# Gate logits of the first groups taken apart from their values, and five routing batches, in an attention kernel with top-2 experts

## The diff under test

- The gate logits of groups 0 to 3 (`AHEAD` = 4) come from small matmuls of their own (`gate_logits`, 16 columns and 8 columns), summed by VectorE into `logits`. Their values are made last, after those of groups 4 to 15 (`ORDER`).
- The routing batches are 2, 2, 3, 4 and 5 groups in place of 2, 3, 5 and 6.
- GpSimd does the third chain of normalising terms (tiles 16 to 31) behind the scatters of the first batch, and folds the value weights; ScalarE folds the query and key weights. The third part of x is loaded after those weights.
- ScalarE normalises group f + 3 behind the eviction of step f, no longer ahead of it.
- The steps of the expert weights' split move by some places in the loop.

```diff
-BATCHES = (2, 3, 5, 6)
+BATCHES = (2, 2, 3, 4, 5)
+AHEAD = BEND[1]
...
+        def gate_logits(pe, f):
+            pe.wait_ge(gw_split, 1)
+            pe.wait_ge(xt_lo, f + 1)
+            after(pe, logits_done, f - 1)
+            for t in range(GT):
+                tokens = slice(f * GW + t * P, f * GW + (t + 1) * P)
+                both_sums = ps_g(f)[:, t].rearrange("p h e -> p (h e)")
+                for k in range(KD):
+                    nc.tensor.matmul(both_sums, k_hi[:, k, tokens], gw_both[:, k, :], start=k == 0, stop=False,
+                                     skip_group_check=True)
+                for k in range(KD):
+                    mm = nc.tensor.matmul(both_sums[:, 0:E], k_lo[:, k, tokens], gw_both[:, k, 0:E], start=False,
+                                          stop=k == KD - 1, skip_group_check=True)
+            mm.then_inc(logits_ready, 1)
...
-                    load_x(sp, 2)
                     sp.dma_start(wq_sb[:], rows(wq)).then_inc(qk_in, 16)
                     sp.dma_start(wk_sb[:], rows(wk)).then_inc(qk_in, 16)
+                    load_x(sp, 2)
...
+                    less_first(nc.gpsimd, wv_f, wv_sb, 2).then_inc(v_folded, 1)
                     layer_norm_terms(pool, nc.gpsimd, Steps(pool, ln_steps[1]), 1)
...
+                    product(0)
+                    pe.wait_ge(pool_const, 6)
+                    xn_transposes(pe, 0)
+                    xn_transposes(pe, 1)
+                    gate_logits(pe, 0)
+                    gate_logits(pe, 1)
+                    product(1).then_inc(v_product, 1)
...
+            ORDER = list(range(AHEAD, NG)) + list(range(AHEAD))
+            RANKS = {BEND[b] + 1: b for b in range(2, len(BATCHES))}
...
-                layer_norm_terms(pool, nc.gpsimd, Steps(pool, ln_steps[2]), 2)
                 for b, end in enumerate(BEND):
                     if b == 1:
-                        pool.wait_ge(small_in, 16)
-                        pool.wait_ge(qk_in, 32)
-                        less_first(nc.gpsimd, wq_f, wq_sb, 0)
-                        less_first(nc.gpsimd, wk_f, wk_sb, 1).then_inc(qk_folded, 1)
-                        pool.wait_ge(qk_folded, 1)
+                        layer_norm_terms(pool, nc.gpsimd, Steps(pool, ln_steps[2]), 2)
+                    if b == 2:
+                        pool.wait_ge(qk_folded, 2)
...
+                ranks(0)
                 xn_transposes(pe, 2)
                 xn_transposes(pe, 3)
-                ranks(0)
-                for f in range(2, 2 * NG):
+                gate_logits(pe, 2)
+                gate_logits(pe, 3)
+
+                xn_transposes(pe, AHEAD)
+                pe.wait_ge(v_low, 1)
+                pe.wait_ge(logits_done, AHEAD)
+                ranks(1)
+                xn_transposes(pe, AHEAD + 1)
+                for f in range(AHEAD, NG + AHEAD + NG):
                     if f + 2 < NG:
                         xn_transposes(pe, f + 2)
+                    if f in RANKS:
+                        ranks(RANKS[f])
...
-                    if f < NG:
-                        values(f)
+                    if f - AHEAD < NG:
+                        values(f - AHEAD)
                     else:
...
-                for f in range(2, 2 * NG):
+                for f in range(AHEAD, NG + AHEAD + NG):
                     if f + 2 < NG:
                         xn_high(act, f + 2)
-                    if f + 3 < NG:
-                        normalise(act, f + 3)
...
-                    if f < NG:
-                        split_v(f)
+                    if f - AHEAD < NG:
+                        split_v(f - AHEAD)
                     else:
-                        split_k(f - NG)
...
+                        split_k(f - AHEAD - NG)
+                    if f + 3 < NG:
+                        normalise(act, f + 3)
```

More of the change, by code:

```diff
@@ L135, in build @@
         x_all = sb("x_all", [P, NT, D], F32, phase12, "right")
+        gw_both = sb("gw_both", [P, KD, 2 * E], F32R, phase12, "right")
         a_hi = sb("a_hi", [P, KD, D], F32R, phase12, "right")
@@ L176, in build @@
         ln_done = [sem(f"ln_done{n}") for n in range(len(XPARTS))]
-        stats_done, qk_folded = sem("stats_done"), sem("qk_folded")
+        stats_done, qk_folded, gw_split = sem("stats_done"), sem("qk_folded"), sem("gw_split")
+        logits_ready, logits_done = sem("logits_ready"), sem("logits_done")
         ew_in, ew0_in = [sem("ew_in0"), sem("ew_in1")], sem("ew0_in")
@@ L241, in layer_norm_terms, with ps_g @@
             unit.tensor_scalar(shift[:, tiles], g, -0.5, None, ALU.mult).then_inc(ln_done[part], 1)
+        ps_v = ps("ps_v", [P, 2, GT, BANK], phase12)
+        def ps_g(f):
+            return ps_v[:, f % 2, 0, 0:GT * 2 * E].rearrange("p (t h e) -> p t h e", t=GT, h=2)
+        def gate_logits(pe, f):
[12 more added lines that the diff above has]
+            mm.then_inc(logits_ready, 1)
         with nc.Block() as block:
@@ L258, in build @@
                 wk_sb = sb("wk_sb", [P, KD, D], F32, ph)
-                ps_b = ps("ps_b", [P, KD, D], ph)
+                ps_b = ps_a
                 v_in, o_in, qk_in, small_in, gate_in = map(sem, ("v_in", "o_in", "qk_in", "small_in", "gate_in"))
@@ L300, in _ @@
                                             pattern=[[1, P]], channel_multiplier=-1).then_inc(pool_const, 1)
+                    pool.wait_ge(v_in, 16)
+                    pool.wait_ge(small_in, 16)
+                    less_first(nc.gpsimd, wv_f, wv_sb, 2).then_inc(v_folded, 1)
                     layer_norm_terms(pool, nc.gpsimd, Steps(pool, ln_steps[1]), 1)
@@ L305, in _, with product @@
                 def _(pe):
+                    def product(h):
+                        for k in range(KD):
+                            mm = nc.tensor.matmul(ps_b[:, h, :], wv_f[:, k, h * P:(h + 1) * P], wo_sb[:, k, :],
+                                                  start=h > 0 and k == 0, stop=k == KD - 1)
+                        return mm
                     pe.wait_ge(dve_const, 2)
@@ L324, in _ @@
                     normalise(act, 0)
+                    normalise(act, 1)
                     xn_high(act, 0)
-                    normalise(act, 1)
+                    xn_high(act, 1)
                     act.wait_ge(v_product, 1)
                     nc.scalar.copy(vg_hi[:, :, 0:D], ps_b[:]).then_inc(v_high, 1)
+                    for full, raw, col in ((wq_f, wq_sb, 0), (wk_f, wk_sb, 1)):
+                        act.wait_ge(qk_in, 32)
+                        for k in range(KD):
+                            nc.scalar.activation(full[:, k, 1:], raw[:, k, 1:], ACT.Identity, scale=-1.0, bias=raw[:, k, 0:1])
+                        nc.scalar.mul(full[:, :, 0:1], small_sb[:, :, E + col:E + col + 1], -1.0).then_inc(qk_folded, 1)
                 @block.vector
@@ L344, in _ @@
                     statistics(dve, range(XEND[0]))
[L346 to L351, removed]
+                    layer_norm_terms(dve, nc.vector, Steps(dve, ln_steps[0]), 0)
+                    dve.wait_ge(small_in, 16)
                     dve.wait_ge(gate_in, 16)
@@ L356, in _ @@
                     dve.wait_ge(w_steps, 1)
+                    nc.vector.tensor_copy(gw_both[:, :, 0:E], gw_f[:]).then_inc(w_steps, 1)
                     nc.vector.tensor_copy(vg_hi[:, :, D:], gw_f[:]).then_inc(w_steps, 1)
-                    dve.wait_ge(w_steps, 2)
-                    nc.vector.tensor_tensor(vg_lo[:, :, D:], gw_f[:], vg_hi[:, :, D:].bitcast(F32), ALU.subtract)
-                    statistics(dve, range(XEND[0], XEND[1]))
+                    dve.wait_ge(w_steps, 3)
+                    nc.vector.tensor_tensor(gw_both[:, :, E:], gw_f[:], gw_both[:, :, 0:E].bitcast(F32), ALU.subtract)
+                    nc.vector.tensor_tensor(vg_lo[:, :, D:], gw_f[:], vg_hi[:, :, D:].bitcast(F32), ALU.subtract
+                                            ).then_inc(gw_split, 1)
+                    statistics(dve, range(XEND[0], XEND[0] + 2))
                     xn_low(dve, 0)
-                    dve.wait_ge(v_high, 1)
-                    nc.vector.tensor_tensor(vg_lo[:, :, 0:D], ps_b[:], vg_hi[:, :, 0:D].bitcast(F32), ALU.subtract
-                                            ).then_inc(v_low, 1)
+                    statistics(dve, range(XEND[0] + 2, XEND[0] + 6))
+                    xn_low(dve, 1)
+                    statistics(dve, range(XEND[0] + 6, XEND[1]))
             vals = sb("vals", [P, NT, VW + D], F32R)
-            ps_v = ps("ps_v", [P, 2, GT, BANK], phase12)
             vg_ready, v_hi = sem("vg_ready"), sem("v_hi")
@@ L374, in build @@
             A_STEP = 11
-            ENDS_STEP = NG + 3
+            ORDER = list(range(AHEAD, NG)) + list(range(AHEAD))
+            RANKS = {BEND[b] + 1: b for b in range(2, len(BATCHES))}
+            ENDS_STEP = NG + 6
+            DIFFS, HIGHS, LOWS = ((NG + 3, NG + 5, NG + 6, NG + 7), (NG + 5, NG + 6, NG + 7, NG + 8),
```

(130 more changed lines are left out.)

## The computation

```python
xn = _layernorm(x, axis=-1)
# attention
q, k, v = xn @ Wq.T + bq, xn @ Wk.T + bk, xn @ Wv.T + bv
qk = q @ k.T
theta = 0.5 + 0.2 * sigmoid(qk) + 0.15 * tanh(qk) + 0.1 * relu(qk)
s = (softmax(theta) @ v) @ Wo.T + bo
# experts
gates = softmax(xn @ gate_w.T + gate_b)
top_gates, top_idx = top_k(gates, 2)
g = silu(sum over the two of top_gates * (xn @ expert_w[top_idx].T + expert_b[top_idx]))
out = x + s * g
```

## Baseline

| | |
|---|---|
| median of 3 runs | 974.39 us (971.1 to 979.38) |
| the profiled execution, time | 977.37 us |
| the profiled execution, span | 975.6 us |
| mean granted TensorE clock | 0.979 |
| TensorE matmul busy | 914.2 us (94%) |
| VectorE busy | 670.4 us (69%) |
| ScalarE busy | 627.6 us (64%) |
| GpSimd busy | 714.9 us (73%) |

### One profiled run, no edit

One profiled execution on the slowest core, in us unless ns is written; L12 is line 12 of the kernel. 1 busy time (PEld: TensorE's weight loads), 2 busy tenths in 40 slices (PEclk: granted clock), 3 DMA queues, 4 the chain that ended last, 5 costly groups with the idle time before them and its releaser, 6 DMA issues.

```text
span 975.6 us, 18613 instructions
## 1 busy us (share of the span) xinstructions
PE 914.2 (94%) x7372; PEld 899.4 (92%) x7372; DVE 670.4 (69%) x866; ACT 627.6 (64%) x777; POOL 714.9 (73%) x430
## 2 busy tenths in 40 slices
PE   4798878997899999999999999999999999999987
PEld 3788778886899999999999999999999999999977
DVE  7666684434676767777777767776767776767775
ACT  3563345553776767677777777776767676767763
POOL 2766720000898999999898989898989899999931
PEclk9798989998999999999999999999999999999999
DMA  9766547673011111102010101010101111110101
GB/s 314 269 230 197 175 132 240 217 242 105 7 38 34 34 33 34 53 14 60 12 55 22 50 23 44 23 44 28 39 28 40 31 35 34 33 34 11 39 27 34
DMA packets 53863, 75.92 MB, mean 78 GB/s; under 512 B 6034, under 2 KB 35219, under 8 KB 53395
## 3 DMA queue, kind: packets, MB, share of 16 engines
q1 hardware_dynamic: 41728, 47.72, 16.0%
q0 software_dynamic: 6144, 16.79, 5.5%
q10 hardware_dynamic: 5906, 10.24, 2.9%
HBM read 39.60 MB, written 35.13 MB: 77 GB/s over the span
## 4 chain that ended last, share of the span: by engine, by line
PE 78%; DVE 7%; DMA 7%; ACT 5%; issue 3%; SPq 0%; ACTq 0%; DVEq 0%
PE ps_s L718 36%; PE ps_o L1017 11%; PE ps_o L1018 11%; PE ps_o L1019 11%; DMA expert_out_scratch<-y_sb 4%; DMA x_all<-in_x 2%; PE ps_y L786 1%; PE ps_v L449 1%; PE ps_v L436 1%; ACT y_sb L817 1%; PE ps_r L461 1%; DVE ring L740 1%; DVE p_lo L1143 1%; ACT th L725 1%; ACT p_hi L1087 1%
## 5 line engine op out<-in xcount | busy, mean ns | idle before, releaser
L1195 POOL TENSOR_TENSOR ring<-ring,top_z 128x1024 f32<-128x1024 f32 x120 | 289.7, 2414 | 114.0 <-ACT top_z L1063 113.0
L1201 POOL TENSOR_TENSOR p_lo<-ring,p_hi 128x1024 fp32r<-128x1024 f32 x118 | 285.1, 2416 | 53.3 <-ACT p_hi L1087 53.3
L718 PE MATMUL ps_s<-xq_hi,k_hi 128*128 128x256 f32 x1008 | 289.1, 287 | 16.8 <-DVE ring L745 10.6
L718 PE MATMUL ps_s<-xq_hi,k_lo 128*128 128x256 f32 x1008 | 287.4, 285 | 0.0
L718 PE MATMUL ps_s<-xq_lo,k_hi 128*128 128x256 f32 x1008 | 287.4, 285 | 0.0
L1017 PE MATMUL ps_o<-vals,p_hi 128*128 128x258 f32 x960 | 273.5, 285 | 3.1 <-DVE p_lo L1143 3.1
L1018 PE MATMUL ps_o<-vals,p_hi 128*128 128x256 f32 x960 | 271.3, 283 | 0.0
L1019 PE MATMUL ps_o<-vals,p_lo 128*128 128x258 f32 x960 | 270.9, 282 | 0.0
L745 DVE SCALAR_TENSOR_TENSOR ring<-ps_s,ring 128x1024 f32<-128x1024 f32 x126 | 153.9, 1221 | 124.5 <-ACT ps_s L729 124.5
L718 PEld LDWEIGHTS ps_s<-xq_hi,k_hi 128*128 128x128 f32 x1008 | 194.9, 193 | 18.2 <-DVE ring L745 11.6
L1087 ACT CAST p_hi<-ring 128x1024 fp32r<-128x1024 f32 x128 | 134.5, 1051 | 107.1 <-PE ps_o L1019 103.7
(11 more groups left out here) (204 smaller groups left out, 1138.4 us busy)
## 6 DMA issues: line engine op xcount, KB each, us to landing
xr<-expert_rows_scratch SPq DMA_DIRECT2D x39, 256.0 KB, 3.2
expert_out_scratch<-y_sb ACTq DMA_DIRECT2D x39, 256.0 KB, 3.2
xn_t_scratch<-k_hi SPq DMA_DIRECT2D x16, 256.0 KB, 3.2
xn_t_scratch<-k_lo SPq DMA_DIRECT2D x16, 256.0 KB, 3.8
xq_hi<-xn_t_scratch SPq DMA_DIRECT2D x16, 256.0 KB, 2.7
xq_lo<-xn_t_scratch SPq DMA_DIRECT2D x16, 256.0 KB, 3.0
x_in<-in_x SPq DMA_DIRECT2D x32, 128.0 KB, 2.1
out_y<-x_in SPq DMA_DIRECT2D x32, 128.0 KB, 1.9
```

The source lines that it names most:

```text
L718: mm = nc.tensor.matmul(chunk_ps(s)[:, kt, :], left, right, start=n == 0, stop=n == 3 * KD - 1)
L1195: nc.gpsimd.tensor_tensor(ring[d % RING][:], ring[d % RING][:], top_z[:, d // CPB % 2].broadcast_to([P, KPC, GW]), ALU.subtract).then_inc( ...
L1201: nc.gpsimd.tensor_tensor(p_lo[:, e % PBUF], ring[e % RING][:], p_hi[:, e % PBUF].bitcast(F32), ALU.subtract).then_inc(p_lo_done, 1)
```

## On the chip

The edit cost 2.8% of the run time.

The changed kernel takes 1002.11 us (median of 4, 997.79 to 1008.3) beside 975.72 us for the kernel before: a ratio of 1.0284, 95% interval 1.0245 to 1.0322 (the two medians divide to 1.0270). It is slower, by nearly twice what was forecast. The profiled execution took 1006.31 us, with a span of 1004.5 us; the other three took 1008.3, 997.79 and 997.91 us, so the profile shows one of the two longer ones.

What follows compares the result with a forecast made beforehand. The prediction took the chain of TensorE, ScalarE and VectorE before the expert units as the bound, with the TensorE-bound score loop unchanged. Its terms, 10 - 3 + 6 + 1 = 14 us, gave 988 us, between 976 and 995.

Steps and rivals of the forecast that it cites:

- the price of a step: Loop over groups: the next transposes wait about 3.8 us, so seven plain steps lose 1.4 us each, 10 us.
- the start: Earliest stage, with a fold on GpSimd and two small batches: costs about 1 us more.
- the sum of 14: First 136 us, before the expert units: 10 - 3 + 6 + 1 = 14 us later.
- The loop: Loop over groups: normalising behind the eviction lengthens seven plain steps, 10 us in all.
- The smaller batches: Routing waits: each shortened by 1 to 1.5 us, giving back about 3.
- The values at the end: Four groups whose values follow last: 4 x 1.5 us of added TensorE time, 6 us on top.
- The scatters: GpSimd's row scatters: starting about 6 us earlier, they end earlier, stay hidden and are worth next to nothing.
- The rival: Units wait for scattered rows, routing waits absorb longer steps, earlier scatters bring units forward by 5 us: 969 us.

## Afterwards

### Why the direction was right and the size wrong

**The main cause.** ScalarE normalises group f + 3 behind the eviction of group f's values, so TensorE's next transposes wait for TensorE's own values. With that one line put back the changed kernel takes 982.46 us, a ratio of 1.0069 to the kernel before in place of 1.0284. With that one line alone moved in the kernel before, it takes 990.91 us, a ratio of 1.0137. Put alone, the new place costs 14.4 us (990.91 against 976.5); taken out of the changed kernel it gives back 19.7 (1002.11 to 982.46), and what makes the two differ is open. The prediction named this step and gave it 3.8 us in place of 2.38; the traces show 3.84 and 3.85 where TensorE runs at its upper clock.

**The step that failed: the price of a step, taken at one clock.** The sum charged 1.4 us for each of seven plain steps, with the matmuls' duration from the kernel before. In the profiled execution four of the six steps without ranks or routing waits took 5.4 to 5.5 us, with matmuls 0.22 us apart, and so did the values behind the ranks at 64.7 us. That spacing is the lower clock, 1.2 GHz: the granted clock was 0.60 between 64 and 75 us, and in the kernel before with the order alone changed, where the same steps take 5.49 us, it was 0.50 from 35 to 41. Such a step leaves TensorE idle for 1.73 of 5.49 us, while ScalarE evicts and normalises. With 12 useless matmuls put into each gap, the stretch from 64 to 75 us has a clock of 1.00, steps of 3.85 us, and the kernel takes 995.5 us, a ratio of 1.0200. So filling the gaps was worth 0.8 per cent, 8 us by the ratios and 6.6 by the medians, and the lower clock should have stood in the sum as a term of its own. The Trainium skill, "TensorE: Matmul & The Clock Gate", Part 1, says that the low clock is the default and that activity lifts it. The trace agrees in part: with the gaps filled the matmuls stay 0.12 us apart from 43.7 us to the wait for the last ranks, but they came to that spacing just before the first of the added ones, and the changed kernel's own steps from 74.64 to 89.91 us keep it with unfilled gaps of 1.73 us. Why the clock is low in some steps of one order and not in others is open.

**A second step that failed: the start.** It was put at 1 us and took 5.1. The two together, 7.4 us of the lower clock in the profiled execution that no term stood for and 4.1 us too little for the start, are 11.5 of the 12.1 us by which the first expert unit came later than the sum of 14 said.

By stretches of the profiled executions, in us ("normalising ahead" is the changed kernel with that line put back, "gaps filled" the one with the useless matmuls):

| stretch | before | changed | normalising ahead | gaps filled |
|---|---|---|---|---|
| start to transposes of group 6 | 35.57 | 40.66 | 40.41 | 40.80 |
| to the end of the last ranks | 48.6 | 64.4 | 47.3 | 57.0 |
| to the first scores | 25.0 | 30.2 | 31.3 | 31.1 |
| to the first expert unit | 27.1 | 27.1 | 27.9 | 27.8 |

- **The loop.** The hand-over alone is 57.0 - 47.3 = 9.7 us, and 10 was forecast. The clock adds 64.4 - 57.0 = 7.4, and none was forecast. Both are differences of single executions, which have low-clock stretches of their own: 12 matmuls behind the first ranks of the loop took 2.77 us with the normalising ahead and 1.57 with the gaps filled, so the near match of 9.7 and 10 is in part luck. The smaller batches were to give back 3; with the normalising ahead the stretch is 1.3 us shorter than before. Both hold 13 groups: 13 of values there, 12 of values and one of keys in the kernel before.
- **The start.** About 1 us was forecast, 5.1 measured (40.66 against 35.57). Two groups of separate logits take 3.6 us of TensorE (14.81 to 18.4) and again 3.4 us (28.94 to 32.3), and GpSimd's normalising terms begin at 18.62 in place of 16.48, since VectorE puts two low parts between the statistics. All of TensorE's work there is at the long spacing, where before the values of the first two groups ran 0.12 us apart from 17.6 us on. The second batch is routed ahead of group 6 too, and its choice and ranks stand in the chain from 32.5 to 38.1 us. How the 5.1 us divide between these wasn't isolated.
- **The values at the end.** 6 us were forecast for four groups; the stretch behind the last ranks grew by 5.2 us, and holds four groups more, three of values and one of keys. This term was right to within a microsecond, though no run shows it alone: with most of the matmuls of the last four groups' values left out, beside the kernel with the normalising ahead, the way from ranks to keys fell by 3.5 us and the way to the first unit by 2.4, in one execution.
- **The scatters.** They were said to end earlier and to stay hidden, and earlier ones to be worth next to nothing. They start 6.2 us earlier, but in the changed kernel the last is issued at 142.34 in place of 128.25, 14.1 us later, since the last batch's ranks end at 105.03 in place of 84.14: "end earlier" missed. They do stay hidden, as the first unit comes 20 us behind the last of them. With the normalising ahead, the last is issued at 126.00 and the first unit still waits for the chain of scores, until 146.86: that earlier scatters gain nothing holds.
- **The rival,** in which the routing waits absorb the longer steps and the units gain from earlier rows, fell: the loop's stretch grew by 15.8 us.

The sum, 5.1 + 15.8 + 5.2 = 26.1 us, is the shift of the first unit. The spans of these two executions differ by 28.9, so 2.8 us more come behind it; the medians differ by 26.4. With the normalising ahead the shift is still 10.6 us, 4.8 of it at the start and 6.3 behind the ranks, and 8.2 us of it show in the span.

### What to carry to other kernels

When an instruction moves past a wait in an engine's order, write out the new cycle engine by engine: if an engine's next item comes to depend on its own last one through the others, work that ran side by side adds up. Then ask what share of the new step TensorE is idle in, and price its matmuls at both clocks: a step with more gaps can also stand at the lower clock for longer, and here the filled gaps were worth 6.6 us by the medians. Feeding a queue earlier (here the scatters) pays only where that queue sets the end.

### What the runs showed that was not expected

- Tiny matmuls were no cheaper than wide ones. A matmul of 16 or 8 columns, each with a weight load of 128 columns, started every 0.21 us (16 of them from 28.94 to 32.3), and one of 264 columns every 0.22 at the lower clock. The weight loads tell the clock state: 333 ns here, 330 ns for the values from 64.8 to 73 us, where the granted clock reads 0.52, and 188 ns from 75.3 to 82 us, where it reads 1.00. The separate logits cut the columns by more than 16 and save almost nothing for each matmul. The Trainium skill, "TensorE: Matmul & The Clock Gate", section "Back-to-back issue gap", says that the spacing is set by both the weight load and the matmul; the trace agrees with it, as the spacing stayed at 0.21 to 0.22 us from 8 to 264 columns while every matmul had its load of 330 to 333 ns.

```profile
L259 PEld LDWEIGHTS ps_v<-gw_both,k_hi x8: 286/333/333, 28.9 to 31.6; 128*128 128x128 f32 x8
L259 PE MATMUL ps_v<-gw_both,k_hi x8: 351/361/361, 28.9 to 31.7; 128*128 128x16 f32 x8
```

- The granted clock of a stretch can read 1.00 while TensorE runs slowly. In the changed kernel it reads so from 40 to 57 us, where the matmuls stand 0.22 us apart; lower values appear only from about 62 us on (in the row below, the last three numbers are the granted clock, the DMA share and GB/s). That the clock is low there is read from the spacing and from the values' weight loads of 330 ns. The spacing of like matmuls is the safer reading.

```profile
40.00:57.00 17.00, 11.26 (x48) 10.34 (x48) 5.48 (x15) 7.34 (x18) 9.19 (x16) 1.00 0.55 186
```
